# A cross-network tower: setup in rounds of four banks, X0 turned in one round, two slots of embedding rows, and some copies moved to later groups

## The edit

The setup turns W1 and the folded W0 in three rounds of four banks, each with one signal at its end, so all of W1 is turned before the first step; before, six pieces of W1 were turned there, and four in the first step. The first X0 is turned into the four ring banks in one round, and ScalarE and VectorE copy two banks each; before, it went through one bank of `side` in four rounds, all copied by ScalarE. The gathered rows and the indices have two slots: the rows of the first two chunks are gathered one after the other at the start, and the gathers of a later chunk are spread over all sixteen slices of a step. The rounding of X1 (`X1_HI_AT`, `X1_LO_AT`) and six copies of G go to later groups.

```diff
+    G_OUT_AT[8:14] = [(11, 1), (12, 1), (13, 1), (14, 1), (15, 1), (15, 9)]
-    X1_HI_AT = {1: (6, 7), 0: (14, 7)}
-    X1_LO_AT = {1: (6, 9), 0: (15, 1)}
+    X1_HI_AT = {1: (7, 1), 0: (15, 2)}
+    X1_LO_AT = {1: (7, 3), 0: (15, 4)}
-    GATHERS = (3, 3, 0, 0, 2, 2, 5, 2, 2, 2, 3, 2, 3, 2, 5, 3)
+    GATHERS = (2, 3, 2, 3, 2, 3, 3, 2, 2, 2, 3, 2, 3, 2, 3, 2)
-        idx = sb("idx", [P, FIELDS], i32)
-        e_in = sb("e_in", [P, FIELDS, D])
+        idx = sb("idx", [P, FIELDS, 2], i32)
+        e_in = sb("e_in", [P, FIELDS, 2, D])
+        def rows_in(eng, chunk, slot):
+            after(eng, gathered[slot], 8 * FIELDS * (chunk + 2 - slot))
+        ROUNDS = (((0, 1, 2, 3), ()), ((4, 5), (0, 1)), ((6, 7, 8, 9), ()))
+        SETUP = RING * len(ROUNDS)
...
@@ gpsimd: the start @@
-            nc.gpsimd.tensor_copy(idx[:, :], ids_sb[:, 0, :]).then_inc(idx_ready, 1)
+            nc.gpsimd.tensor_copy(idx[:, :, :], ids_sb[:, 0:2, :].rearrange("p c f -> p f c")).then_inc(idx_ready, 1)
             pool.wait_ge(idx_ready, 1)
-            for f in range(FIELDS):
-                gather(0, f)
+            for slot in range(2):
+                for f in range(FIELDS):
+                    gather(slot, f)
...
@@ gpsimd: slice d of a step @@
+                    if gathers and d == 0:
+                        next_index()
                     if made:
                         multiply_pairs(*made)
...
+                    first = sum(GATHERS[:d])
+                    if gathers:
+                        for f in range(first, first + 2):
+                            gather(odd, f)
                     for r in range(SLICES):
                         if layer1 and BLOCK_AT[r] == d:
                             make_block(c, r, odd)
...
+                    if gathers:
+                        for f in range(first + 2, first + GATHERS[d]):
+                            gather(odd, f)
                     if made:
                         lower_pairs(*made)
...
@@ scalar @@
+            for n, (w1_pieces, v_pieces) in enumerate(ROUNDS):
+                act.wait_ge(setup_ps, n + 1)
...
-                    if not layer1 and (d, g) == W1_REST_AT:
-                        for q in range(W1_EARLY, GROUPS):
-                            w1_upper(q)
+                    if not layer1 and (d, g) == X0T_OUT_AT[0]:
+                        act.wait_ge(first_x0t_ps, 1)
+                        for q in range(0, 2):
+                            nc.scalar.activation(
+                                x0_t(0).rearrange("p (b d) -> p d b", d=D)[:, 4 * q:4 * q + 4, :],
+                                ring[0:WRAPPED, q, :].rearrange("p (d b) -> p d b", d=4),
+                                ACT.Copy).then_inc(x0t_ready, 1)
...
@@ vector @@
-                    if (d, g) == W1_REST_AT:
-                        for q in range(W1_EARLY, GROUPS):
-                            w1_lower(q)
+                    if (d, g) == X0T_OUT_AT[0]:
+                        dve.wait_ge(first_x0t_ps, 1)
+                        for q in range(2, 4):
+                            nc.vector.tensor_copy(
+                                x0_t(0).rearrange("p (b d) -> p d b", d=D)[:, 4 * q:4 * q + 4, :],
+                                ring[0:WRAPPED, q, :].rearrange("p (d b) -> p d b", d=4)).then_inc(x0t_ready, 1)
...
@@ tensor @@
+                    if not layer1 and (d, g) == X0T_AT[0]:
+                        pe.wait_ge(e_ready, 1)
+                        for q in range(4):
+                            pe.wait_ge(setup_lo, SETUP - RING + q + 1)
+                            for i in range(4):
+                                last = nc.tensor.transpose(ring[0:TURNED, q, i * P:(i + 1) * P],
+                                                           e_df[:, 4 * q + i, :], ident[:, :])
+                        last.then_inc(first_x0t_ps, 1)
```

More of the change, by code:

```diff
@@ L113, in build_tower @@
     BLOCK_SLOTS = 4
-    GATHERS = (3, 3, 0, 0, 2, 2, 5, 2, 2, 2, 3, 2, 3, 2, 5, 3)
-    INDEX_SLICE = 4
-    LATE = sum(GATHERS[:INDEX_SLICE])
+    GATHERS = (2, 3, 2, 3, 2, 3, 3, 2, 2, 2, 3, 2, 3, 2, 3, 2)
     assert sum(GATHERS) == FIELDS
-    X0_AFTER = TILES - 1
-    W1_PIECE, W1_FIRST, W1_EARLY = 2, 2, 6
-    W1_REST_AT = (6, 0)
+    W1_PIECE = 2
+    W2_TURNED_AT = (6, 0)
     ctx = ExitStack()
@@ L214, in build_tower @@
         w2_ready = sem("w2_ready")
-        idx_ready, gathered, e_ready = sem("idx_ready"), sem("gathered"), sem("e_ready")
+        idx_ready, e_ready = sem("idx_ready"), sem("e_ready")
+        gathered = [sem(f"gathered{s}") for s in range(2)]
+        first_x0t_ps = sem("first_x0t_ps")
         x0t_ps, x0t_ready, x0_out, xb_in = sem("x0t_ps"), sem("x0t_ready"), sem("x0_out"), sem("xb_in")
@@ L263, in steps @@
         def steps(eng, step, tail, unrolled=False):
-            step(-1, 1, layer1=False, following=True, previous=False, gathers=True)
+            step(-1, 1, layer1=False, following=True, previous=False, gathers=False)
             step(0, 0, layer1=True, following=True, previous=False, gathers=True)
@@ L353, in xb_back @@
                     if not layer1:
-                        sp.wait_ge(setup_ps, W1_FIRST + SETUP_V)
+                        sp.wait_ge(setup_ps, 2)
                     sp.dma_start(xb[:, 1 - odd, :, :], x0_dram.rearrange("(g b) d f -> (b d) g f", b=SAMPLES)
@@ L394, in _, with gather @@
         def _(pool):
-            def gather(chunk, f):
+            def gather(slot, f):
                 nc.gpsimd.indirect_dma_start(
-                    e_in[:, f, :], None, tables[f], bass.IndirectOffsetOnAxis(ap=idx[:, f:f + 1], axis=0)
-                ).then_inc(gathered, 16)
+                    e_in[:, f, slot, :], None, tables[f],
+                    bass.IndirectOffsetOnAxis(ap=idx[:, f, slot:slot + 1], axis=0)).then_inc(gathered[slot], 16)
             nc.gpsimd.memset(ident[:, :], 0.0).then_inc(zeroed, 1)
@@ L404, in _ @@
             pool.wait_ge(ids_in, 16)
-            nc.gpsimd.tensor_copy(idx[:, :], ids_sb[:, 0, :]).then_inc(idx_ready, 1)
+            nc.gpsimd.tensor_copy(idx[:, :, :], ids_sb[:, 0:2, :].rearrange("p c f -> p f c")).then_inc(idx_ready, 1)
             pool.wait_ge(idx_ready, 1)
-            for f in range(FIELDS):
-                gather(0, f)
+            for slot in range(2):
+                for f in range(FIELDS):
+                    gather(slot, f)
             def step(c, odd, layer1, following, previous, gathers):
                 def next_index():
[L412 to L415, removed]
+                    rows_in(pool, c, odd)
+                    nc.gpsimd.tensor_copy(idx[:, :, odd], ids_sb[:, c + 2, :]).then_inc(idx_ready, 1)
+                    pool.wait_ge(idx_ready, c + 2)
+                    pool.wait_ge(e_ready, c + 1)
                 def multiply_pairs(chunk, i):
@@ L488, in _ @@
         def _(act):
[L490 to L498, removed]
-                w1_upper(q)
[L500 to L509, removed]
+            for n, (w1_pieces, v_pieces) in enumerate(ROUNDS):
+                act.wait_ge(setup_ps, n + 1)
+                for q in v_pieces:
+                    for i, t in enumerate(range(4 * q, min(4 * q + 4, PAIR_TILES))):
+                        rows = ROWS_OF[t]
+                        last = nc.scalar.activation(v_hi[0:rows, t, :], ring[0:rows, q, i * H:(i + 1) * H], ACT.Copy)
+                    last.then_inc(setup_hi, 1)
+                for i, q in enumerate(w1_pieces):
+                    width = piece_width(q)
+                    nc.scalar.activation(w1_hi[:, BANK * q:BANK * q + width],
+                                         ring[:, len(v_pieces) + i, 0:width], ACT.Copy).then_inc(setup_hi, 1)
             def step(c, odd, layer1, following, previous, gathers):
@@ L519, in move_x0 @@
                 def move_x0():
-                    after(act, gathered, 16 * FIELDS * (c + 2))
-                    after(act, x0t_ps, 4 * (c + 1))
+                    rows_in(act, c + 1, 1 - odd)
+                    after(act, x0t_ps, 4 * c)
                     after(act, x0_out, 16 * (c + 1))
@@ L525, in move_x0 @@
                         act.wait_ge(e_cleared, 1)
-                    turned = e_in[:, :, :].rearrange("p f d -> p d f")
+                    turned = e_in[:, :, 1 - odd, :].rearrange("p f d -> p d f")
                     nc.scalar.activation(e_df[:, :, 0:FIELDS], turned, ACT.Copy)
@@ L551, in evacuate_x0t @@
                 def evacuate_x0t(q):
-                    after(act, x0t_ps, 4 * (c + 1) + q + 1)
-                    if layer1 and q == 0:
+                    after(act, x0t_ps, 4 * c + q + 1)
+                    if q == 0:
                         for s in range(2):
@@ L563, in side_work @@
                 def side_work(d, g):
-                    if not layer1 and (d, g) == W1_REST_AT:
-                        for q in range(W1_EARLY, GROUPS):
-                            w1_upper(q)
+                    if not layer1 and (d, g) == X0T_OUT_AT[0]:
```

(85 more changed lines are left out.)

## The computation

```python
# 1024 samples, 39 fields of 16 numbers, 39 tables
e = stack([tbl_f[ids[:, f]] for f in range(39)], axis=1)          # (1024, 39, 16)
def cin(X0, Xi, W, b):                                            # H = 128 rows of W
    Wr = W.reshape(H, 39, Xi.shape[1])
    return einsum('hjk,bjd,bkd->bhd', Wr, X0, Xi) + b[None, :, None]
X1 = cin(e, e, W0, b0); X2 = cin(e, X1, W1, b1); X3 = cin(e, X2, W2, b2)
z = concatenate([X1.sum(2), X2.sum(2), X3.sum(2)], axis=1)        # (1024, 384)
h = concatenate([z, dense_ctx], axis=1)                           # (1024, 400)
h = maximum(h @ W_top1 + b_top1, 0); h = maximum(h @ W_top2 + b_top2, 0)
y = h @ W_top3                                                    # (1024, 1)
```

## Where the time went without the edit

| | before |
|---|---|
| median of three runs | 1373.17 us (1373.04 to 1373.47) |
| profiled execution, its own time | 1375.36 us |
| its span in the profile | 1373.5 us |
| TensorE matmul busy | 1276.7 us (93%) |
| VectorE busy | 1083.1 us (79%) |
| ScalarE busy | 1051.0 us (77%) |
| GpSimd busy | 889.3 us (65%) |
| mean granted clock of TensorE | 0.969 |

### One profiled run, no edit

How to read it: one execution, slowest core, us unless ns; L and a number is a source line. 1 busy time by engine, 2 the same in 40 slices (tenths; PEclk the granted TensorE clock), 3 DMA queues, 4 the chain that set the end, 5 groups by cost and what they waited for, 6 DMA issues and landing times. The chain is left out here.

```text
span 1373.5 us, 23044 instructions
## 1 busy us (share of the span) xinstructions
PE 1276.7 (93%) x6037; PEld 1041.5 (76%) x6037; DVE 1083.1 (79%) x2678; ACT 1051.0 (77%) x3352; POOL 889.3 (65%) x662
## 2 busy tenths in 40 slices
PE   2259999999999999999998999999999999999998
PEld 2147777788877887788876888788877888778877
DVE  3047898977888788977888788987889778887895
ACT  1136988887888878887887878877888888887784
POOL 6665688757787678866787577867688445454100
PEclk7568999999999999999999999999999999999999
DMA  6163322222221311223121231223122222210000
GB/s 223 19 120 86 59 58 52 57 54 54 57 57 45 73 44 41 61 57 60 45 70 34 48 69 45 56 59 74 31 55 60 47 52 57 53 46 21 1 1 1
DMA packets 68858, 75.57 MB, mean 55 GB/s; under 512 B 47441, under 2 KB 53074, under 8 KB 68594
## 3 DMA queue, kind: packets, MB, share of 16 engines
q1 hardware_dynamic: 58582, 70.97, 21.5%
q0 software_dynamic: 9984, 2.58, 2.1%
q10 hardware_dynamic: 156, 0.48, 0.1%
HBM read 12.64 MB, written 2.56 MB: 11 GB/s over the span
## 5 line engine op out<-in xcount | busy, mean ns | idle before, releaser
L633 ACT ACTIVATE terms<-ring,xb 128x128 f32<-128x128 f32 x2944 | 837.1, 399 | 218.0 <-PE ring L1032 208.0
L831 DVE SCALAR_TENSOR_TENSOR terms<-ring,xb,terms 128x128 f32<-128x128 f32 x1792 | 508.3, 343 | 105.9 <-PE ring L1032 105.1
L1030 PE MATMUL ring<-w_hi,x_hi 128*128 128x512 f32 (+1 forms) x1280 | 557.3, 435 | 13.7 <-DVE terms L831 8.8
L1032 PE MATMUL ring<-w_hi,x_lo 128*128 128x512 f32 (+1 forms) x1280 | 499.2, 390 | 0.0
L1031 PE MATMUL ring<-w_lo,x_hi 128*128 128x512 f32 (+1 forms) x1280 | 498.3, 389 | 0.0
L788 DVE TENSOR_REDUCE x_r<-terms 128x32 f32<-128x800 f32 x512 | 488.6, 975 | 0.1
L438 POOL TENSOR_TENSOR pairs_lo<-pairs,pairs_hi 117x1024 fp32r<-117x1024 f32 (+1 forms) x104 | 250.1, 2405 | 266.4 <-ACT pairs_hi L540 266.4
L396 POOL DMA_INDIRECT e_in<-in_tbl,idx x312 | 300.8, 964 | 89.7 <-issue 81.7
L1030 PEld LDWEIGHTS ring<-w_hi,x_hi 128*128 128x128 f32 x1280 | 242.7, 190 | 81.4 <-DVE terms L831 27.9
L1032 PEld LDWEIGHTS ring<-w_hi,x_lo 128*128 128x128 f32 x1280 | 241.3, 188 | 50.7
L1031 PEld LDWEIGHTS ring<-w_lo,x_hi 128*128 128x128 f32 x1280 | 243.8, 190 | 42.7
(11 more groups left out here) (98 smaller groups left out, 641.3 us busy)
## 6 DMA issues: line engine op xcount, KB each, us to landing
pairs<-x_both SPq DMA_DIRECT2D x312, 156.0 KB
x_rep<-x_both SPq DMA_DIRECT2D x45, 156.0 KB
e_in<-in_tbl,idx POOLq DMA_INDIRECT x312
terms<-in_L_rec_W SPq DMA_DIRECT2D x1, 2496.0 KB, 10.4
x_scratch<-e_df SPq DMA_DIRECT2D x8, 312.0 KB, 8.7
xb<-x_scratch SPq DMA_DIRECT2D x8, 312.0 KB
g_t<-in_L_rec_W SPq DMA_DIRECT2D x4, 512.0 KB, 7.9
x_r<-x_both SPq DMA_DIRECT2D x8, 156.0 KB
```

Source lines behind the costliest of these rows:

```text
L633: last = nc.scalar.activation(term(d, ACT_BEFORE[d][g] + i), twos(ring[:, (GROUPS * d + g) % RING, i * H:(i + 1) * H]), ACT.Copy, scale=sc ...
L831: nc.vector.scalar_tensor_tensor(out=acc, in0=y, scalar=scale_of(j, d, odd), in1=acc, op0=ALU.mult, op1=ALU.add).then_inc(dve_unit, 1)
L1030: nc.tensor.matmul(acc, x1_hi[:, x], w1_hi[:, w], start=True, stop=False)
L1032: nc.tensor.matmul(acc, x1_lo[:, x], w1_hi[:, w], start=False, stop=True).then_inc(y_group, 1)
```

## On the chip

Run time went up by 0.59%.

The changed kernel takes 1382.11 us (median of 8 runs, 1380.82 to 1383.49), the kernel before 1373.63 (8 runs, 1373.04 to 1376.32): ratio 1.0059, with a 95% interval of 1.0048 to 1.0070. It is slower by 8.5 us. The profiled execution took 1382.41 us, its span is 1380.6.

The account below looks back on a forecast made before the run. TensorE was taken to bound the middle of the program, while gathers and X0's turning and copies set the start. From 1373.2 us, 3.6 at the start and 1.1 from later rounding and copies came off: 1368.5, between 1362 and 1377.

Parts of the forecast that it names:

- The start: Before the second layer's first matmul (111.12 us): X0 turned through four banks stands at 61.4 us, 3.6 earlier, all kept.
- The gathers in two slots: On GpSimd: second chunk's 39 gathers no longer wait for the first's move; 78 end near 101 us, before it is needed.
- The later rounding and copies: In the steady part: moving X1's rounding and copies of G gains about one microsecond of TensorE's 7.1 us of waits.
- The way to the other side: VectorE's lower X1 part makes TensorE's fourth bank 0.8 us late, both halves, eight chunks: 12.8 lost, 1382.4; slower chance 0.20.

## Review

### Why the prediction was wrong

**The main cause.** The forecast was 1368.5 us, between 1362 and 1377; the kernel took 1382.11. The change moves ScalarE's upper part of X1's second half (1.13 us) to a place directly ahead of a copy of G that TensorE waits for. TensorE's wait there rose from 0.25 to 1.25 us in each of eight chunks, 2.6 to 10.7 us in all, and nothing behind it makes that up, since TensorE has almost no other idle time in the steady part (it was busy for 158.4 of the 160 us from 300 to 460 in the kernel before). Moving this half alone in the kernel before cost 7.9 us (1383.31 against 1375.38), and turning the order of the two ScalarE instructions in the changed kernel, with the rounding left late, brought it from 8.5 us above the kernel before (1382.11 against 1373.63) to the same time (1375.28 against 1375.38).

**The start, forecast as 3.6 us earlier: right.** X0 itself was ready 3.1 us earlier, not 3.6: its transposes began 0.35 us later than before (56.47 against 56.12), sixteen of them took 3.47 us where 3.0 were expected, and two copies on each of two engines 1.87 where 2.1 were. The second layer began 3.44 us earlier in the two profiled executions (107.68 against 111.12). That this comes so near to 3.6 is in part luck, since the beginning of the second layer scatters by 1.6 us among the five profiled kernels with the new setup. With X1 and G left at the old places the kernel took 1371.77 us against 1375.38: the new start and gathers gain 3.6 us when nothing is lost behind them.

**The gathers in two slots, forecast as off the path: right in sum.** With them and the new start alone, six steps of the steady part (timed from ScalarE's move of gathered rows in one step to the same move six steps later) took 937.5 us, against 937.3 before: four of the steps together 0.7 us less, and the one with the loop's return 1.0 more (161.8 against 160.8). At the start of the changed kernel the 78 gathers ended at 108.7 us and not near 101 as estimated; a few took 1.6 to 3.1 us where most took 0.94. GpSimd's next product began at 112.01, when the transfer that it waited for had landed, so the gathers held nothing up.

**The later rounding and copies, forecast as about one microsecond gained: this step failed.** It looked only at the 7.1 us that TensorE waited for VectorE's products in the middle of the program (2.64 of them at the loop's return) and took these as what could be won or added to. It put TensorE's wait for ScalarE at nothing: it did not follow what stands behind the moved instruction on its own engine. The same view of the kernel before, from 300 to 1260 us, held the line:

```profile
PE side L936 <- ACT g_t L546: 1.6, 6, 0.3
```

The order of the points (slice, group) shows it without a run: the G made at (6,9) was copied at (7,2), X1's upper part came to (7,1), and the next matmul of G, at (7,2) on TensorE, waits for that copy. The wait before of 0.25 us said that this copy was already just late, so no slack was left. The copy now began 1.00 us after the upper part did (the two overlap by 0.13 in the profile), and all of that appeared: 1.0 us in each chunk, 8 in all.

The Trainium skill, in "PSUM — Partial Sum Buffer", section "Engine vs sequencer instructions", says that the queues of ScalarE, VectorE and GpSimd are strictly first in, first out, and that matmuls keep the order of the program. The trace agrees: the copy of G started 1.0 us after the upper part ahead of it (812.27 and 811.27), though TensorE's matmul of its G had begun at 808.84 and taken 0.70, and the ring matmul behind the waiting matmul of G (812.87) started after it, at 813.25.

**The way to the other side, 1382.4 us: VectorE's lower part of X1 between two of its groups makes a ring bank 0.8 us late at both halves of eight chunks.** The time came out so, but by another path, so this nearness is luck: at the second half the idle time stood ahead of the matmul of G and not ahead of ring matmuls. What VectorE's part did cost was at the first half, at (15,4): TensorE's wait there rose in each of six chunks, from between 0.62 and 0.72 us to between 1.02 and 1.27, and with the copy of G ahead, putting this half back shortened six steps by 2.5 us (941.1 to 938.6). With the second half alone moved in the kernel before, TensorE's waits for VectorE's products rose only from 8.8 to 9.2 us in all. So the mechanism that was named as the rival exists, at about half of its price of 0.8 us (0.4 to 0.6) and, as far as these runs show, at one half of X1 only.

**The sum.** 3.4 gained at the start, 8.1 lost on the copy of G, 3.3 more of waits for VectorE's products: 8.0 us slower by these three, against 7.1 between the two profiled spans and 8.5 between the medians. Smaller terms are not in it: about 1.5 us more in the step with the loop's return, and about 0.2 less in each other step with the new start and gathers.

### What to carry to other kernels

When a schedule moves an instruction to a later place on an engine that works in order, look first at what stands directly behind it there, and whether the engine that sets the pace waits for that. If it does, expect to pay about the length of the moved instruction, less any slack (here 1.0 us of 1.13). A wait that is already there and short (0.25 us here, once per chunk) says that the slack is used up, not that the place is harmless. Several changes that are timed together can hide one another: here a new start that gained 3.6 us and later points for the rounding of X1 that lost about 12 (8.5 and 3.6, an estimate from two pairs of medians).

### What was not expected of the hardware

At the loop's return TensorE is idle for 2.64 us in the kernel before (first line) and 2.73 in the changed one:

```profile
731.76 0.79 PE L1030 MATMUL ring<-w_hi,x_hi 128*128 128x512 f32 x1 [2.64 <-DVE terms L831]
```

```profile
732.78 0.79 PE L1018 MATMUL ring<-w_hi,x_hi 128*128 128x512 f32 x1 [2.73 <-DVE terms L822]
```

Its granted clock falls behind it: from 730 to 740 us it was 0.83 in the kernel before and 0.66 in the changed one (part of that time at 1.2 GHz, part at 2.4). It need not fall: in the kernel before with the second half of X1 late the idle time was 2.58 us, and the clock was 1.00 from 730 to 760 us. The columns are the stretch, its length, then busy time and instructions of TensorE, its weight load, VectorE, ScalarE and GpSimd, the granted clock, the DMA share and GB/s; the first row is of the kernel before, the second of the changed one:

```profile
730.00:740.00 10.00, 8.24 (x29) 6.33 (x29) 6.32 (x16) 6.03 (x21) 9.00 (x8) 0.83 0.26 59
```

```profile
730.00:740.00 10.00, 7.27 (x20) 5.63 (x20) 4.99 (x15) 4.96 (x19) 5.88 (x4) 0.66 0.23 59
```

The step that holds the loop's return took 160.8 us before and 163.4 after, while the steps on either side of it grew only from 157.2 to 158.25; that leaves about 1.5 us for the return. This step is longer than its neighbours by 3.3 and 3.6 us in the two kernels with the old start and gathers, and by 4.8 to 5.4 in the five with the new ones, wherever X1 and G stand. So the difference comes with the new start and gathers; which part of them causes it was not tried. The fall of the clock hardly explains it: of the two kernels with the old start and gathers, the one in which the clock fell is the longer by only 0.3 us, and of the new ones that with the copy of G ahead, with a clock of 0.83 from 730 to 740 us, is longer there (5.4) than the changed kernel with 0.66 (5.1).
